# The routed feed-forward of a two-layer block in three parts of 16, 8 and 8 batches

### What is the reference?

```python
def _L1_ffn_ref(hidden_states, gate_w, e_bias, gate_proj, up_proj, down_proj, shared_gate_w, shared_up_w, shared_down_w):
    topk_idx, topk_weight = _gate(x_flat, gate_w, e_bias)      # 16 experts in 4 groups, top 4 of the best 2 groups
    g = jnp.einsum('th,eih->eti', x, gate_proj)                # hidden 256, inner 128
    u = jnp.einsum('th,eih->eti', x, up_proj)
    inter = jax.nn.silu(g) * u
    expert_out = jnp.einsum('eti,ehi->eth', inter, down_proj)
    sel = expert_out[topk_idx, jnp.arange(T)[:, None]]
    y = jnp.einsum('tkh,tk->th', sel, topk_weight)
    shared_out = jax.nn.silu(sg) * su @ shared_down_w.T        # one shared expert for every row
    return y + shared_out
x = x + jnp.tanh(g_xattn[1]) * _L1_xattn_ref(_layernorm(x), ...)
x = x + jnp.tanh(g_ffn[1]) * _L1_ffn_ref(_layernorm(x), ...)
```

### What was edited?

- The slot tables are three, for 16, 8 and 8 batches. Their pairs are 40, 24 and 24, with the shared pairs 104 in all. There are three padding fills, three counts and three tables.
- 9 shared pairs come first, 3 stand among part 0's pairs, 4 last. Part 0 needs only rows sent in attention.
- Answers of part 0 are asked for during part 1, those of part 1 during part 2.
- The targets of the scatters are worked out on VectorE. Low halves of the weights go to VectorE and GpSimd by turns.
- The last 8 batches are sent as a mark and two sends behind each of 16 routed pairs, where it was one send behind each of 32.
- The first loads of rows to send come after the first loads of pairs.
- In attention, VectorE's second copy of a batch moves ahead of the first normalising.

```diff
-PART_OF = (0, 0, 0, 0, 1)
-PART_START, PART_B = (0, 24), (24, 8)
+PART_OF = (0, 0, 1, 1, 2)
+PART_START, PART_B = (0, 16, 24), (16, 8, 8)
+PARTS = len(PART_B)
...
-        for q in range(2):
+        for q in range(PARTS):
             heads = self.XS[q][0:E1 * REGION[q], :].rearrange("(t r) n -> r t n", r=REGION[q])[0:P]
...
-        sp.wait_ge(self.spare_in, 128)
+        sp.wait_ge(self.spare_in, 64 * PARTS)
...
                 evacuate(n, us[0], to(0))
+                evacuate(n, us[1], to(1))
                 normed(b, 0)
-                evacuate(n, us[1], to(1))
...
-FIRST, LATE = 12, 4
-KIND = ["shared"] * FIRST + [0] * TILES_OF[0] + [1] * TILES_OF[1] + ["shared"] * LATE
+FIRST, LATE = 9, 4
+AMONG = (16, 21, 26)
+KIND = ["shared"] * FIRST
+for _r in range(TILES_OF[0]):
+    KIND += [0, "shared"] if _r in AMONG else [0]
+KIND += [q for q in range(1, PARTS) for _ in range(TILES_OF[q])] + ["shared"] * LATE
...
-        exps_at, squash_at, groups_at, experts_at, weights_at, within_at, choice_at, placed_at = 10, 12, 14, 16, 18, 20, 22, 24
-        counted_at = {0: 0, placed_at + 1: 1}
-        tabled_at = {2: 0, placed_at + 3: 1}
+        exps_at, squash_at, groups_at, experts_at, weights_at, within_at, choice_at, placed_at = 9, 11, 13, 15, 17, 19, 21, 23
+        counted_at = {0: 0, 4: 1, placed_at + 1: 2}
+        tabled_at = {2: 0, 6: 1, placed_at + 3: 2}
...
-        answered_from = STARTS_OF[1] + NX + 4
+        answered_from = [STARTS_OF[q + 1] + NX + 4 for q in range(PARTS - 1)]
         asked_at, combined_at = {}, {}
-        for k in range(PART_B[0]):
-            asked_at.setdefault(answered_from + k * 3 // 4, []).append(k)
-            combined_at.setdefault(answered_from + k * 3 // 4 - 4, []).append(k)
+        for q in range(PARTS - 1):
+            for i in range(PART_B[q]):
+                at = answered_from[q] + i * (STARTS_OF[q + 1] + TILES_OF[q + 1] - answered_from[q]) // PART_B[q]
+                asked_at.setdefault(at, []).append(PART_START[q] + i)
+                combined_at.setdefault(at - 4, []).append(PART_START[q] + i)
...
-            for h in range(FORMER):
-                mark(h)
-                send(h, 0)
-                send(h, 1)
-            for k in range(EARLY, EXPERTS):
-                low(k)
-            for r in range(AHEAD):
-                targets(ROUTED[r])
+            for i in range(2 * FORMER):
+                if 2 * i + 1 < EXPERTS:
+                    low(2 * i + 1)
+                if i % 2 == 0:
+                    mark(i // 2)
+                send(i // 2, i % 2)
             for r, j in enumerate(ROUTED):
-                if r + AHEAD < len(ROUTED):
-                    targets(ROUTED[r + AHEAD])
                 scatter(j)
-                i = r + FIRST - sends_from
-                if i == 0:
+                h = FORMER + r - SENDS_FROM
+                if h == FORMER:
                     pool.wait_ge(R.idx_up, LAST + 1)
-                if 0 <= i < 2 * (len(SENDS) - FORMER):
-                    if i % 2 == 0:
-                        mark(FORMER + i // 2)
-                    send(FORMER + i // 2, i % 2)
+                if FORMER <= h < len(SENDS):
+                    mark(h)
+                    send(h, 0)
+                    send(h, 1)
...
+                if j + 2 < PAIRS_ALL and not is_shared(j + 2):
+                    targets(j + 2)
                 if j >= 2 and is_shared(j - 2):
                     add(j - 2)
                 for k in (2 * j + 1, 2 * j + 2):
-                    if k < EARLY:
+                    if k < EXPERTS and k % 2 == 0:
                         low(k)
```

More of the change, by code:

```diff
@@ L1085, in __init__ @@
         self.nc = nc
-        self.XS = [nc.dram_tensor(f"slots{q}", (512 * P, WIDE), F32, kind="Internal").ap() for q in range(2)]
-        self.answer_rows = [(PART_B[q] * TOP + 2 * E1) * P for q in range(2)]
-        self.YT = [nc.dram_tensor(f"answers{q}", (2 * self.answer_rows[q], D), F32, kind="Internal").ap() for q in range(2)]
+        self.XS = [nc.dram_tensor(f"slots{q}", (512 * P, WIDE), F32, kind="Internal").ap() for q in range(PARTS)]
+        self.answer_rows = [(PART_B[q] * TOP + 2 * E1) * P for q in range(PARTS)]
+        self.YT = [nc.dram_tensor(f"answers{q}", (2 * self.answer_rows[q], D), F32, kind="Internal").ap() for q in range(PARTS)]
     def stage(self, m):
-        self.marks = m.sb("marks", [P, 2, 2, E1, 2])
+        self.marks = m.sb("marks", [P, PARTS, 2, E1, 2])
         self.spare_up, self.spare_in = m.sem("spare_up"), m.sem("spare_in")
@@ L1124, in __init__ @@
         self.below = m.sb("below", [P, NG, NG])
-        self.ebase = m.sb("ebase", [P, 2, E1])
+        self.ebase = m.sb("ebase", [P, PARTS, E1])
         self.mv, self.sd, self.rs = m.sb("mv", [P, MOST, 2]), m.sb("sd", [P, MOST]), m.sb("rs", [P, MOST])
@@ L1131, in __init__ @@
         self.few, self.few2 = m.sb("few", [P, MOST]), m.sb("few2", [P, MOST])
-        self.before, self.running = m.sb("before", [P, E1 * MOST]), m.sb("running", [P, E1])
+        self.before, self.running = m.sb("before", [P, E1 * MOST]), m.sb("running", [P, PARTS, E1])
         self.others = m.sb("others", [P, E1])
@@ L1349, in count_within @@
         if c and PART_OF[c - 1] == q:
-            link(v.tensor_tensor(self.others[:], self.others[:], self.running[:], ALU.subtract))
+            link(v.tensor_tensor(self.others[:], self.others[:], self.running[:, q], ALU.subtract))
         link(v.tensor_tensor(before, before, self.others[:].unsqueeze(2).to_broadcast([P, E1, n]), ALU.subtract))
-        v.tensor_copy(self.running[:], before[:, :, n - 1])
+        v.tensor_copy(self.running[:, q], before[:, :, n - 1])
         link(v.tensor_tensor_scan(rows(upto), rows(self.first[:, 0:n, :]), rows(sel), 0.0, ALU.mult, ALU.add))
@@ L2003 @@
 PER = 3 * KD * I1
-TILES_OF = tuple(table_pairs(q) for q in range(2))
+TILES_OF = tuple(table_pairs(q) for q in range(PARTS))
 SHARED_PAIRS = B // 2
-FIRST, LATE = 12, 4
-KIND = ["shared"] * FIRST + [0] * TILES_OF[0] + [1] * TILES_OF[1] + ["shared"] * LATE
+FIRST, LATE = 9, 4
[4 more added lines that the diff above has]
+KIND += [q for q in range(1, PARTS) for _ in range(TILES_OF[q])] + ["shared"] * LATE
 PAIRS_ALL = len(KIND)
@@ L2010 @@
 NTH = [sum((KIND[i] == "shared") == (KIND[j] == "shared") for i in range(j)) for j in range(PAIRS_ALL)]
-STARTS_OF = (KIND.index(0), KIND.index(1))
+STARTS_OF = tuple(KIND.index(q) for q in range(PARTS))
 LAST = len(CHUNKS) - 1
@@ L2014 @@
 FORMER = 2 * CHUNKS[LAST - 1][1]
-EARLY = 12
+SENDS_FROM = 12
 def moe(nc, A, C, R, acc, stat3, out):
     NX, NY, NR, NT, NS, NM = 6, 5, 3, 2, 4, 8
-    AHEAD = 4
     N = 2 * P
@@ L2047, in moe @@
         lane = sb("lane", [P, 1])
-        aside = left[:, 2 * 3 * 64:2 * 5 * 64].bitcast(I32).rearrange("p (q s j) -> p q s j", q=2, s=2)
+        aside = left[:, PARTS * 3 * 64:PARTS * 5 * 64].bitcast(I32).rearrange("p (q j s) -> p q j s", q=PARTS, s=2)
         spread = R.s1[0:64, :].rearrange("p (s j) -> p s j", s=2)
@@ L2051, in moe @@
         col = sb("col", [P, 3, 32])
-        table = left[0:1, 0:2 * 3 * 64].bitcast(I32).rearrange("p (q a j) -> p q a j", q=2, a=3)
+        table = left[0:1, 0:PARTS * 3 * 64].bitcast(I32).rearrange("p (q a j) -> p q a j", q=PARTS, a=3)
         psX, psU, psY = ([ps(f"{n}{k}", [P, 512]) for k in range(2)] for n in ("psX", "psU", "psY"))
@@ L2062, in moe @@
         sent = [sem(f"sent{k}") for k in range(NS)]
-        w_hi, w_early, w_late, t_done, x_hi, x_lo, u_done, s_up, i_up, i_done, i_hi, i_lo, y_done, y_up, d_up, g_up = (
-            sem(n) for n in ("w_hi", "w_early", "w_late", "t_done", "x_hi", "x_lo", "u_done", "s_up", "i_up", "i_done", "i_hi", "i_lo", "y_done", "y_up", "d_up", "g_up"))
+        w_hi, w_even, w_odd, t_done, x_hi, x_lo, u_done, s_up, i_up, i_done, i_hi, i_lo, y_done, y_up, d_up, g_up = (
+            sem(n) for n in ("w_hi", "w_even", "w_odd", "t_done", "x_hi", "x_lo", "u_done", "s_up", "i_up", "i_done", "i_hi", "i_lo", "y_done", "y_up", "d_up", "g_up"))
         made, r_done, r_free, col_up, table_up, marked, c_up, c_step, stored, added, aside_up = (
@@ L2073, in moe @@
         scored_at = {2 + 2 * i: i for i in range(4)}
-        exps_at, squash_at, groups_at, experts_at, weights_at, within_at, choice_at, placed_at = 10, 12, 14, 16, 18, 20, 22, 24
-        counted_at = {0: 0, placed_at + 1: 1}
-        tabled_at = {2: 0, placed_at + 3: 1}
-        sends_from = placed_at + 2
+        exps_at, squash_at, groups_at, experts_at, weights_at, within_at, choice_at, placed_at = 9, 11, 13, 15, 17, 19, 21, 23
+        counted_at = {0: 0, 4: 1, placed_at + 1: 2}
+        tabled_at = {2: 0, 6: 1, placed_at + 3: 2}
         order = []
@@ L2105, in split @@
         def split(eng, k):
-            if k < EARLY:
-                eng.wait_ge(w_early, k + 1)
-            else:
-                eng.wait_ge(w_late, k - EARLY + 1)
+            eng.wait_ge(w_odd if k % 2 else w_even, k // 2 + 1)
         def x_count(j):
```

(75 more changed lines are left out.)

### What does the profiler show before the change?

One profiled execution on the slowest core, in us unless ns is written; L12 is line 12 of the kernel. 1 busy time (PEld: TensorE's weight loads), 2 busy tenths in 40 slices (PEclk: granted clock), 3 DMA queues, 4 the chain that ended last, 5 costly groups with the idle time before them and its releaser, 6 DMA issues. The chain is left out here.

```text
span 1484.9 us, 28060 instructions
## 1 busy us (share of the span) xinstructions
PE 1171.9 (79%) x9258; PEld 1069.9 (72%) x9258; DVE 945.7 (64%) x2039; ACT 789.5 (53%) x2201; POOL 531.4 (36%) x659
## 2 busy tenths in 40 slices
PE   3766413999489999999999998998649998778764
PEld 2555213898478888888888888897648997778664
DVE  4888594554166666656776577767757864335666
ACT  3555313555256666656665666656546675446441
POOL 4443135464200000110016510455153578788541
PEclk9676556999789999999999999999779999989896
DMA  3339772564330000010003310233176566657995
GB/s 91 114 127 259 228 132 83 144 163 132 63 98 9 9 8 1 23 30 2 8 23 125 125 30 1 75 126 123 42 249 209 162 193 192 198 167 220 293 287 208
DMA packets 139523, 177.12 MB, mean 119 GB/s; under 512 B 21984, under 2 KB 120448, under 8 KB 139392
## 3 DMA queue, kind: packets, MB, share of 16 engines
q1 hardware_dynamic: 110928, 122.62, 29.1%
q0 software_dynamic: 17792, 43.14, 9.0%
q10 hardware_dynamic: 10672, 9.65, 2.2%
HBM read 107.28 MB, written 68.09 MB: 118 GB/s over the span
## 5 line engine op out<-in xcount | busy, mean ns | idle before, releaser
L1617 ACT ACTIVATE attend_s<-attend_s,attend_less 128x128 f32<-128x128 f32 x512 | 198.4, 392 | 108.6 <-DVE attend_less L1758 108.6
L2269 POOL DMA_INDIRECT answers<-moe_yb,moe_dst x160 | 158.1, 988 | 94.2 <-ACT moe_yb L2364 56.0
L1572 POOL TENSOR_TENSOR router_xn<-rest_acc,router_mv 128x512 f32<-128x512 f32 x12 | 12.6, 1046 | 443.2 <-DVE router_rs L1234 387.1
L1635 ACT ACTIVATE attend_pt<-attend_psS 128x1024 f32<-128x1024 f32 x64 | 65.6, 1025 | 95.6 <-PE attend_psS L1909 95.4
L81 PE MATMUL moe_psU<-moe_wh,moe_xl 128*128 (+1 forms) x384 | 113.3, 295 | 0.0
L82 PE MATMUL moe_psU<-moe_wl,moe_xh 128*128 (+1 forms) x384 | 111.9, 291 | 0.0
L83 PE MATMUL moe_psU<-moe_wh,moe_xh 128*128 (+1 forms) x384 | 111.7, 291 | 0.0
L1202 POOL DMA_INDIRECT slots<-router_row,router_idx x80 | 80.6, 1007 | 79.7 <-DMA router_row<-normed_rows 61.5
L1756 DVE SCALAR_TENSOR_TENSOR attend_s<-attend_psS,held_bias 128x1024 f32<-128x1024 f32 x64 | 78.0, 1218 | 44.2 <-PE attend_psS L1902 44.1
L2422 DVE TENSOR_TENSOR moe_it<-moe_it,moe_psU 128x256 f32<-128x256 f32 x96 | 40.2, 418 | 102.8 <-ACT moe_it L2346 102.4
L81 PE MATMUL attend_psJ<-attend_xh,held_low 128*128 128x256 f32 x256 | 81.0, 316 | 26.0 <-DVE attend_q_t L1793 22.8
(11 more groups left out here) (386 smaller groups left out, 4118.5 us busy)
## 6 DMA issues: line engine op xcount, KB each, us to landing
moe_xg<-slots SPq DMA_DIRECT2D x160, 129.0 KB
moe_both<-answers SPq DMA_DIRECT2D x28, 512.0 KB, 5.1
router_row<-normed_rows SPq DMA_DIRECT2D x40, 256.0 KB, 2.9
slots<-mix_zero SPq DMA_DIRECT2D x4, 2048.0 KB, 18.4
layer_raw<-in_wi_dram SPq DMA_DIRECT2D x8, 1024.0 KB, 5.0
layer_raw<-in_wo_dram SPq DMA_DIRECT2D x8, 1024.0 KB, 7.0
moe_raw<-in_gex_dram SPq DMA_DIRECT2D x17, 384.0 KB, 4.1
moe_both<-normed_rows SPq DMA_DIRECT2D x24, 256.0 KB, 3.8
```

Source lines behind the costliest of these rows:

```text
L1617: last = nc.scalar.activation(s[:, g, j, :], s[:, g, j, :], ACT.Exp, bias=less[:, g, j:j + 1], accum_out=sm[:, g, j:j + 1])
L2269: nc.gpsimd.indirect_dma_start(out=R.YT[q], out_offset=bass.IndirectOffsetOnAxis(ap=dst[:, r % NM, s:s + 1], axis=0), in_=yb[:, r % NY, s, ...
```

### How fast was the old version?

| what | before |
|---|---|
| median of 3 runs | 1489.69 us (1484.29 to 1493.74) |
| profiled execution, its time and its span | 1486.57 us, 1484.9 us |
| PE, DVE, ACT, POOL busy in the span | 79%, 64%, 53%, 36% |
| mix of layer 0, about | 0 to 169 us |
| attention, about | 410 to 1080 us |
| feed-forward of layer 1, about | 1084 to 1485 us |
| GpSimd scatter of answers | 160 of 988 ns |
| GpSimd send to slots in the feed-forward | 48 of about 1009 ns |
| loads of answers, queue to landing | 28 of 512 KB, median 5.1 us |
| zero rows into the slot tables | 4 of 2048 KB, median 18.4 us |
| chain of waits, 1220 to 1338 us | mostly GpSimd's sends and scatters |
| chain of waits, 1364 to 1446 us | mostly loads of answers and the adding after them |
| last scatter of answers landed | about 1464 us |

### Did it help?

The kernel needs nearly the same time, 0.38% less.

| | before | after |
|---|---|---|
| median of 20 runs | 1489.90 us (1483.03 to 1495.97) | 1483.76 us (1477.07 to 1489.73) |
| ratio, 95% interval | | 0.9962 (0.9946 to 0.9977) |
| span of the profiled execution | 1484.9 us | 1483.4 us |
| head: start to the first biased score tile of attention | 434.4 us | 449.3 us (+14.9) |
| attention: from there to the last such tile | 628.0 us | 614.6 us (-13.4) |

The change gains 0.4%, some 6 us. The three stages of the one profiled execution of each differ by -1.5 us in sum; single executions spread by about 6 us to each side of the median, and the profiled one took 1486.57 us before, 3.3 us under its median, and 1485.18 us after, 1.4 us over. The stages are cut at the DVE rows that write attend_s from attend_psS.

The account below looks back on a forecast made before the run. Three places with their own limits: attention bound by TensorE, the padding fill after the mix, the feed-forward's pairs. -15 + 11 - 2 = -6 us, a little more on the median: 1480 us, 8 times in 10 between 1449 and 1510.

Parts of the forecast that it names:

- the copies' gain: Attention: the gain from the moved copy of q might be whole, so the median falls a little more than 6 us.
- Attention: Attention: the late copy of q, moved ahead, fits into VectorE's 35.4 us wait for ScalarE's exponentials; about 15 us back.
- The fill: End of layer 0's mix: a third table makes the padding fill 19 us longer, of which 11 us are on the path.
- The feed-forward: Feed-forward: 8 added pairs cost 25 us, 15, 8 and 4 us come back, about -2 us in sum.
- Answers in two stretches: Feed-forward: 16 answer batches in 14 pairs, then 8 in 14, at 4.3 and 3.3 us a pair against 5.0, save some 15 us.
- The way to the slower side: Feed-forward: both answer stages stay near 5 us a pair whatever the DMA load, giving about 1505 us; slower by over 1%: 0.23.
- Targets off GpSimd: Feed-forward: taking the scatters' targets off GpSimd saves about 8 us.
- An earlier first load: Start of the feed-forward: an earlier first load saves 4 us.
- Denser sends: Feed-forward, under GpSimd's sends: the denser sends hold the pairs much as before, when a pair took 3.9 us.

Follow-up runs that it names:

- second execution: The changed kernel run again as it is, against the kernel before beside it: 1480.81 us against 1489.51 us, ratio 0.9941 (0.9914 to 0.9968).

### Why was the prediction right?

The measured gain of 6 us is the rest of two large terms. Moving one VectorE copy in attention gained 13 to 16 us, and the third padding fill at the end of layer 0's mix took 11 to 17 us back, by the start of the loads behind it. The three-part feed-forward itself, which is most of the change, is worth 0 to 3 us. The forecast, 1480 us in a range of 1449 to 1510 us, had this balance: it added up -15, +11 and -2 us to -6 us, and -6.1 us is what the medians show (1489.90 to 1483.76 us). The further 4 us that it took off because the copies' gain "may be whole" did not come. That the feed-forward's term came out so close is in part luck: one of its parts failed, and a gain that the forecast did not count made up for it.

- **Attention, forecast -15 us** from moving VectorE's second copy ahead of a normalising that waits for ScalarE. Right. With the two exchanged lines alone the kernel before fell from 1491.65 to 1475.37 us (0.9896), and attention from 628.0 to 611.7 us; in the changed kernel it is 614.6 us. The reason was half told: the forecast looked at TensorE's wait for the copies of q only, which fell from 22.8 to 17.3 us. The wait for k fell more, from 11.3 to 4.1 us, as the exchanged lines serve both batches of a step, one of which copies q there and the other k. Nor did the copy fill up VectorE's wait for ScalarE, which stayed at 41 us; it only stopped standing behind it. What TensorE's remaining 17.3 us of waiting for q come from is not shown.
- **The fill, forecast +11 us.** Right in kind, low in size. Layer 0's loads start at 182.80 us for 169.81 us, 13.0 us later, and a second execution of the changed kernel has 180.85 us. The mix's own last VectorE instruction ended within 1 us of where it was (169.1 and 169.8 us), so the next stage waited for the fill. A third fill alone in the kernel before brought it to 1.0136 of its time (1513.24 us, 21.6 us more), with these loads at 188.28 us against 171.07 us with two fills on that chip, 17.2 us. The forecast took half of the 37.5 us of the first two fills' queue time as 19 us, of which 8 us were to be hidden by the mix; the third fill's four transfers took 21.8 us of the queue, and 13 of them show. The marks are dear for their size: in the third fill 16 KB held the queue for 3.6 us, where 2048 KB of zero rows held it for 6.6 to 7.9 us. Not all of a hold is the transfer's own: the very first 2048 KB, with no fill ahead of them, held the queue for 0.48 us. The Trainium skill, "DMA: Bandwidth & Descriptors", section "Specifications", puts the smallest transfer for full rate at 512 B. The marks are 8 bytes a row, and the trace agrees in direction at most: 128 times fewer bytes held the queue half as long.
- **The feed-forward, forecast -2 us for 8 more pairs.** Right in the sum: 422.5 us became 419.5 us, and 422.2 us in a second execution. At TensorE's own pace of 2.9 us the 8 pairs are 23 us. Its parts were not all right:
  - *Answers in two stretches, forecast 15 us back at 4.3 and 3.3 us a pair.* Measured 4.0 and 2.9 us, where 24 batches in one stretch had 5.0. With both parts' answers put back into one stretch, in the changed kernel, the feed-forward took 436.5 us, 14 to 17 us more. So this pays for some two thirds of the pairs. The way to the slower side that the forecast named, 5 us a pair whatever the load, which would have made 1505 us, did not come: the chain still runs through the loads of answers in the first stretch, but it is short enough to leave the second to TensorE.
  - *Targets off GpSimd, forecast 8 us.* Put back, they cost 5.5 us of the feed-forward and 7.1 us by the medians. The step behind the number was a shorter GpSimd for each pair, and that was wrong: with the targets back, GpSimd's period under the sends was 5.49 us for 5.39. TensorE's wait for slot rows grew from 8.1 to 17.5 us, but its wait for VectorE's moe_il fell from 27.3 to 20.9 us, so later loads explain a part of the 5.5 us and the rest is open.
  - *An earlier first load, forecast 4 us.* This term failed. The first matmul on moe_psU did start 1 to 2 us earlier against the last score tile (29.1 and 28.1 us behind it, for 30.3), but 80 us behind that tile 9.2 pairs were through moe_psU (9.5 in the second execution), where before had 10.8. Up to the stretch of the sends, 28 pairs took 142 us where 36 took 158 us before, so at 2.92 us a pair the start lost an estimated 8 us more than before (142.1 - 28 x 2.92 = 60, against 157.6 - 36 x 2.92 = 52). That low halves of the weights on GpSimd were to blame fell: with them as before, 9.2 pairs were through and the feed-forward took 422.7 us. In the last 20 of these 80 us TensorE's granted clock was 0.78 (0.80 in the second execution), where before had 1.00. Whether that is a cause of the lost lead or comes with it, no run shows, and what eats the lead is open.
  - *Denser sends, forecast to hold the pairs as before.* Right for each pair, 3.6 us for 3.9. But the sends now last 20 pairs, where they lasted 30, so against TensorE's own pace they cost an estimated 15 us (74 - 20.3 x 2.92) where they cost 30 us (118 - 30.2 x 2.92). These 15 us are in no term of the forecast, and they made up for the failed lead. No run put one send back behind each of 32 pairs, so how much of it comes from the denser sends and how much from the three shared pairs now among them is not shown.

By terms of one execution each: 14.9 - 13.4 - 3.0 = -1.5 us; of the second: 12.2 - 15.0 - 0.3 = -3.1 us. The medians, -6.1 us of 20 runs and -8.7 us of 10, say a little more, within the spread of single executions.

### What carries over to other kernels?

Cost the setup that a further split brings (one more padded table, one more fill), not only the stage that is split: here it took back what another two lines gained. A transfer that ends just before a barrier is hidden only until it grows. Where loads of results crowd one stretch, spread them over more of the steady work: 8 more pairs of computing, 23 us, cost nothing in sum here, and 14 to 17 us of that came from asking for 24 batches of answers in two stretches instead of one. When a sum comes out right, read its terms one by one: here one that was left out hid one that failed.

### What was not expected of the hardware?

- The same fills took different times on different chips: layer 0's loads, behind three fills, started at 180.3 and 180.9 us on one chip, at 182.8 us in the first profile, and at 188.3 to 190.4 us in three executions on another chip. Behind two fills they started at 171.07 us there, close to the 169.81 us of the kernel before, but only because the mix hid the difference: the two fills held the queue until 157.77 us, 7 us longer than the 150.77 us before. Times of the stage before attention, taken on different chips, are therefore good to some 10 us only. Attention with the moved copy spread over 609.2 to 614.6 us, the feed-forward of the changed kernel over 3 us.
- So the gain of the whole change may not hold on every chip. The changed kernel was not run on the chip with the slow fills, but the changed kernel with low halves of the weights as before, whose feed-forward took about the same time, came to 1.0021 (1.0000 to 1.0042) there: no gain.
- Working out a pair's two scatter targets cost little on either engine (154 ns on VectorE, 233 ns on GpSimd); having it in GpSimd's queue instead of VectorE's cost 5.5 us of the feed-forward in all.
